# Per-token largest magnitude of a feed-forward layer: by a strided reduction in SBUF, or by transposes into PSUM and a reduction there

**Profile.** One profiled execution on the slowest core, in us unless ns is written; L12 is line 12 of the kernel. 1 busy time (PEld: TensorE's weight loads), 2 busy tenths in 40 slices (PEclk: granted clock), 3 DMA queues, 4 the chain that ended last, 5 costly groups with the idle time before them and its releaser, 6 DMA issues. The chain is left out here.

```text
span 180.8 us, 2239 instructions
## 1 busy us (share of the span) xinstructions
PE 137.0 (76%) x736; PEld 112.2 (62%) x736; DVE 144.9 (80%) x283; ACT 79.7 (44%) x132; POOL 78.2 (43%) x92
## 2 busy tenths in 40 slices
PE   7997998991997999986994895597389644910951
PEld 5885877781774688974662894496289534900930
DVE  0077466899768599786899979979999999799792
ACT  0644700479041533554940374459237354760120
POOL 4001121985045460355291595254658234039290
PEclk9999999999589999999999579579858975675599
DMA  5999990000000000000000000000100001000003
GB/s 178 278 277 405 327 243 3 0 4 0 2 0 0 2 4 0 0 0 0 0 2 0 4 2 0 0 0 23 44 4 0 0 0 55 20 0 0 5 29 99
DMA packets 4568, 9.08 MB, mean 50 GB/s; under 512 B 910, under 2 KB 3340, under 8 KB 4428
## 3 DMA queue, kind: packets, MB, share of 16 engines
q1 hardware_dynamic: 4256, 8.70, 16.0%
q10 hardware_dynamic: 300, 0.23, 0.5%
HBM read 7.71 MB, written 1.21 MB: 49 GB/s over the span
## 5 line engine op out<-in xcount | busy, mean ns | idle before, releaser
L495 PE MATMUL pair<-linT,xT 128*111 128x256 f32 (+1 forms) x132 | 32.7, 404 | 4.0 <-ACT xT L693 3.5
L495 PEld LDWEIGHTS pair<-linT,xT 128*111 128x111 f32 (+1 forms) x132 | 23.8, 185 | 10.6 <-ACT xT L690 4.4
L405 POOL TENSOR_TENSOR z<-x_flat,s_row 128x666 f32<-128x666 f32 (+1 forms) x12 | 17.9, 1526 | 18.1 <-ACT s_row L769 18.1
L728 ACT ACTIVATE y<-pair,cb_sb,cw_sb 128x333 f32<-128x333 f32 (+2 forms) x32 | 17.4, 598 | 16.4 <-PE pair L537 16.4
L537 PE MATMUL pair<-xq_hi,w1T 128*128 128x334 f32 (+2 forms) x64 | 19.7, 399 | 2.3 <-DVE xq_lo L945 2.3
L537 PE MATMUL pair<-xq_lo,w1T 128*128 128x334 f32 (+2 forms) x64 | 17.9, 370 | 0.0
L957 DVE SCALAR_TENSOR_TENSOR y<-pair,cw_sb,y 128x324 f32<-128x324 f32 (+2 forms) x32 | 15.1, 512 | 3.0 <-ACT x_flat L739 2.5
L537 PEld LDWEIGHTS pair<-xq_hi,w1T 128*128 128x128 f32 x64 | 14.6, 261 | 3.0 <-DVE xq_lo L945 2.6
L905 DVE RECIPROCAL krec<-ksum 128x333 f32<-128x333 f32 (+2 forms) x8 | 15.8, 1988 | 0.0
L328 POOL TENSOR_TENSOR rstd<-var,minus_half 111x1 f32<-111x1 f32 x6 | 5.3, 886 | 22.7 <-DVE var L1081 22.7
L537 PEld LDWEIGHTS pair<-xq_lo,w1T 128*128 128x128 f32 x64 | 14.5, 259 | 0.0
(11 more groups left out here) (123 smaller groups left out, 298.3 us busy)
## 6 DMA issues: line engine op xcount, KB each, us to landing
x_flat<-in_x_dram SPq DMA_DIRECT2D x6, 576.0 KB, 11.9
z<-in_L_ffn_w_dram SPq DMA_DIRECT2D x1, 1024.0 KB, 12.5
y<-in_L_ffn_w_dram SPq DMA_DIRECT2D x1, 1024.0 KB, 14.9
out_dram<-o_sb SPq DMA_DIRECT2D x10, 96.0 KB, 1.7
lin_sb<-in_L_tok_W_lin_dram SPq DMA_DIRECT2D x1, 768.0 KB, 5.2
wk_sb<-in_L_attn_Wk_dram SPq DMA_DIRECT2D x1, 256.0 KB, 10.5
wv_sb<-in_L_attn_Wv_dram SPq DMA_DIRECT2D x1, 256.0 KB, 10.6
wq_sb<-in_L_attn_Wq_dram SPq DMA_DIRECT2D x1, 256.0 KB, 10.8
```

The lines of the kernel that those rows point to most:

```text
L405: nc.gpsimd.tensor_tensor(z_of[f][:, 2 * i:2 * i + 2, :], act_of[f][:, 2 * i:2 * i + 2, :], s_row[:, :T[f]].unsqueeze(1).to_broadcast([P, ...
L495: last = nc.tensor.matmul(ps[:n, j % 2, :D], xT[:, k, FIRST[g] * L + t0:FIRST[g] * L + t0 + n], linT[:, k, :], start=(k == 0), stop=(k == ...
L728: nc.scalar.activation(y(f)[:, k, :], pair(("f1", f, i))[:, b, :T[f]], ACT.Identity, bias=cb_sb[:, k:k + 1], scale=cw_sb[:, k, 1:2]).then_ ...
```

**Old kernel.**

- device time, median of 3 runs: 185.34 us (183.24 to 185.82; all: 183.24, 185.34, 185.82)
- span of the profiled execution, first to last instruction: 180.8 us (the profile gives no other time for that execution)
- busy: TensorE matmul / weight load: 137.0 us (76%) / 112.2 us (62%)
- busy: VectorE / ScalarE / GpSimd: 144.9 us (80%) / 79.7 us (44%) / 78.2 us (43%)
- mean granted TensorE clock: 0.868 of full speed
- group 2: the two maxima over chunks, and their merge: 2.41 + 2.45 us, and 0.51 us
- group 3: the two maxima over chunks, and their merge: 1.71 + 1.71 us, and 1.53 us
- final reductions of `hidden_scales`, group 2 / group 3: 0.69 us for three / 0.49 us for two
- VectorE, first tap of group 3's first chunk pair starts: 154.19 us
- ScalarE starts `scale_row` of group 2 / group 3: 159.52 us / 169.00 us

**Computes.**

```python
def act_quant(x):
    scale = 127.0 / jnp.clip(jnp.max(jnp.abs(x), axis=-1, keepdims=True), 1e-05)
    return jnp.clip(jnp.round(x * scale), -128, 127) / scale

h = bit_linear(x, w1)                      # 256 -> 1024, quantised
h = depthwise_conv1d(h.transpose(0, 2, 1), conv_w, conv_b)   # 3 taps along the tokens
h = jax.nn.silu(h.transpose(0, 2, 1))
out = bit_linear(h, w2)                    # act_quant(h) @ weight_quant(w2): 1024 -> 256
```

**Patch.** For groups 2 and 3 VectorE no longer takes the maximum over the eight chunks. Instead TensorE transposes all eight 128-channel chunks of each token tile into a PSUM pair (`ffn_magnitudes`: 24 transposes for group 2's three tiles, 16 for group 3's two; before there were 3 and 2), and VectorE reduces each tile's 1024 values per token from PSUM in one instruction. Groups 0 and 1 keep the old way. The uses `mag` join the ring: group 2's transposes stand before its successor's `ffn_up`, so that `ffn_up` of chunk pairs 1 and 2 of group 3 take the pairs that `mag` 0 and 1 of group 2 used, which count as emptied once all of group 2's magnitudes are read (`am2_ok`). `scale_row` of group 2 moves ahead of `conv_middle` of the last chunk pair, and VectorE's `hidden_scales` of group 2 ahead of group 3's convolution.

```diff
--- before.py
+++ after.py
@@ -72,8 +72,10 @@
     ring = [("lin", 0), ("lin", 1)] + [("x", 0, k) for k in range(KF)]
     ring += tiles("emb", 0) + [("emb01", 1), ("wsum",), ("hnT", 0), ("k", 0)]
     ring += [u for g in range(G) for u in step_uses(g)]
-    ring += [("xqT", G - 1)] + [("f1", G - 1, i) for i in range(KH // 2)]
-    ring += [("scale", G - 2), ("scale", G - 1)] + tiles("f2_", G - 2) + tiles("f2_", G - 1)
+    ring += [("xqT", G - 1)] + [("mag", G - 2, j) for j in range(NT[G - 2])]
+    ring += [("f1", G - 1, i) for i in range(KH // 2 - 1)] + [("scale", G - 2), ("f1", G - 1, KH // 2 - 1)]
+    ring += [("mag", G - 1, j) for j in range(NT[G - 1])] + tiles("f2_", G - 2)
+    ring += [("scale", G - 1)] + tiles("f2_", G - 1)
     pair_of = {key: n % NPAIR for n, key in enumerate(ring)}
     before = {key: ring[n - NPAIR] for n, key in enumerate(ring) if n >= NPAIR}
 
@@ -166,8 +168,6 @@
         y = channels("y", KH, fp32, y_flat[:, :], TM)
         act_h = channels("act_h", KH, fp32, x_flat[:, 2 * KD * TM:(2 * KD + KH) * TM], TM)
         hmax = sb("hmax", [P, TM])
-
-        hmax_a = kv_sb(SIZES.index(max(SIZES)))[:, 0, :]
         amax2 = sb("amax2", [R, NTM])
         amc2 = sb("amc2", [R, NTM])
         inv2 = sb("inv2", [R, NTM])
@@ -225,9 +225,9 @@
         nm1_ok = sem("nm1_ok")
         xTv_ok = sem("xTv_ok")
         busy_ok = sem("busy_ok")
-        tap2_ok, tap2_added, zv_ok, regrouped, gate_ok, hmaxh_ok, down_ok, last_ok = (
+        tap2_ok, tap2_added, zv_ok, regrouped, gate_ok, down_ok, last_ok = (
             sem(n) for n in (
-            "tap2_ok", "tap2_added", "zv_ok", "regrouped", "gate_ok", "hmaxh_ok", "down_ok", "last_ok"))
+            "tap2_ok", "tap2_added", "zv_ok", "regrouped", "gate_ok", "down_ok", "last_ok"))
 
         def roots1(g):
 
@@ -244,6 +244,7 @@
                 "wc01": (h2_ok, two), "wc2": (h2_ok, all_), "xqT": (lo_ok, n + 1),
                 "wsum": (wmean_d, 1), "w1T": (w1T_ok, 1), "w2T": (w2T_ok, 1),
                 "f1": (conv_ok, n * (KH // 2) + key[-1] + 1 if what == "f1" else 0), "scale": (row_ok, n + 1),
+                "mag": (am2_ok, n + 1),
                 "f2_01": (down_ok, two), "f2_2": (down_ok, all_),
             }[what]
 
@@ -548,10 +549,19 @@
 
             def ffn_row(f):
                 pe.wait_ge(rep_ok, f + 1)
-                ps = pair(("scale", f))
+                ps = take(("scale", f)) if f >= G - 2 else pair(("scale", f))
                 for j, (t0, n) in enumerate(TILES[f]):
                     last = nc.tensor.transpose(ps[:, 1, t0:t0 + n], s_rep[:n, j, :], ident[:n, :n])
                 last.then_inc(row_ps, 1)
+
+            def ffn_magnitudes(f):
+                pe.wait_ge(silu_ok, (f + 1) * (KH // 2))
+                for j, (t0, n) in enumerate(TILES[f]):
+                    ps = take(("mag", f, j))
+                    for k in range(KH):
+                        at = (k % 4) * P
+                        last = nc.tensor.transpose(ps[:n, k // 4, at:at + P], act_of[f][:, k, t0:t0 + n], ident[:, :])
+                    last.then_inc(max_ps, 1)
 
             def down_banks(f):
 
@@ -652,11 +662,12 @@
                     project(g + 1, "k", wk_sb, k_ps)
 
             to_channels(G - 1, "xqT", xq, xq_ok, xqT_ps)
-            for i in range(KH // 2):
+            ffn_magnitudes(G - 2)
+            for i in range(KH // 2 - 1):
                 ffn_up(G - 1, i)
-            ffn_max(G - 2)
             ffn_row(G - 2)
-            ffn_max(G - 1)
+            ffn_up(G - 1, KH // 2 - 1)
+            ffn_magnitudes(G - 1)
             banks = down_banks(G - 2)
             down_chunks(G - 2, banks, 0, 3)
             ffn_row(G - 1)
@@ -837,8 +848,8 @@
             silu(G - 1, 0)
             conv_middle(G - 1, 2)
             silu(G - 1, 1)
+            scale_row(G - 2)
             conv_middle(G - 1, 3)
-            scale_row(G - 2)
             silu(G - 1, 2)
             silu(G - 1, 3)
             scale_row(G - 1)
@@ -978,21 +989,17 @@
                     dve.wait_ge(max_ps, f)
                 largest(f, 0, KH, hmax[:, :T[f]]).then_inc(hmax_ok, 1)
 
-            def hidden_max_first(f):
-
-                largest(f, 0, KH // 2, hmax_a[:, :T[f]]).then_inc(hmaxh_ok, 1)
-
-            def hidden_max_second(f):
-                dve.wait_ge(max_ps, f)
-                largest(f, KH // 2, KH, hmax[:, :T[f]]).then_inc(hmaxh_ok, 1)
-                dve.wait_ge(hmaxh_ok, 2 * (f - G + 3))
-                nc.vector.tensor_tensor(hmax[:, :T[f]], hmax[:, :T[f]], hmax_a[:, :T[f]], ALU.max).then_inc(hmax_ok, 1)
-
             def hidden_scales(f):
-                dve.wait_ge(max_ps, f + 1)
-                ps = pair(("scale", f))
+                if f < G - 2:
+                    dve.wait_ge(max_ps, f + 1)
+                    ps = pair(("scale", f))
                 for j, (t0, n) in enumerate(TILES[f]):
-                    last = nc.vector.tensor_reduce(amax2[:n, j:j + 1], ps[:n, 0, j * P:(j + 1) * P], AX.X, ALU.max)
+                    if f < G - 2:
+                        last = nc.vector.tensor_reduce(amax2[:n, j:j + 1], ps[:n, 0, j * P:(j + 1) * P], AX.X, ALU.max)
+                    else:
+                        dve.wait_ge(max_ps, G - 2 + DONE[f] - DONE[G - 2] + j + 1)
+                        mag = pair(("mag", f, j))[:n, :, :].rearrange("p a b -> p (a b)")
+                        last = nc.vector.tensor_reduce(amax2[:n, j:j + 1], mag, AX.X, ALU.max, apply_absolute_value=True)
                 last.then_inc(am2_ok, 1)
                 dve.wait_ge(am2_ok, f + 1)
                 nc.vector.tensor_scalar(amc2[:, :], amax2[:, :], EPS_Q, 1.0 / QMAX, ALU.max, ALU.mult).then_inc(amc2_ok, 1)
@@ -1151,16 +1158,12 @@
             conv_sides(G - 2, 2)
             token_scales(G - 1)
             conv_sides(G - 2, 3)
-            hidden_max_first(G - 2)
             collect_lo(G - 1)
-            hidden_max_second(G - 2)
+            hidden_scales(G - 2)
             conv_sides(G - 1, 0)
             conv_sides(G - 1, 1)
-            hidden_scales(G - 2)
             conv_sides(G - 1, 2)
             conv_sides(G - 1, 3)
-            hidden_max_first(G - 1)
-            hidden_max_second(G - 1)
             quantise_hidden(G - 2, 0, 2)
             hidden_scales(G - 1)
             quantise_hidden(G - 2, 2, KH // 2)
```

**After the run.** Change in run time: +1.1%.

The changed kernel took 184.42 us (median of 20 runs, 183.21 to 186.65), the kernel before 184.06 us beside it (20 runs, 180.13 to 185.82). The ratio is 1.0111, with a 95% interval of 1.0071 to 1.0150. A later comparison of the same two kernels gave 1.0064 (1.0019 to 1.0109). The ratio compares only those runs of a kernel that lie within 1.5% of its fastest, and since the kernel before had one run at 180.13 us in the first comparison, only 4 of its 20 runs lie so close to it (means of the runs so chosen: 1.0115; with that one run left out: 1.002). So the first ratio hangs on a single run, and the medians of all 20 runs lie only 0.2% apart.

A forecast was written before the change was run, and what follows sets the result against it. VectorE was taken to pace the kernel after 148 us. Group 3's scale row 2 us later, with the tail unchanged and a little less for shorter queues, made 1.5 us net: 186.8 us, range 183.0 to 189.8.

The forecast's parts named there:

- VectorE is spared work: VectorE's reductions in groups 2 and 3: 3.8 us in place of 6.1 us, and 2.5 us in place of 5.4 us.
- 24 transposes at the half clock take 5.5 us: Group 2's transposes on TensorE, at granted clock 0.50 and about 0.23 us each, were to take 5.5 us.
- Group 3's first product 3.7 us later: On TensorE, behind group 2's transposes, it was to start at about 155.1 us instead of 151.43 us, at full clock.
- Group 3's convolution ends 2.6 us later, since its last pair follows group 2's scale row: On VectorE, the convolution was to end near 165 us instead of 162.4 us.
- Group 3's transposes are the exposed 3.7 us behind the last activation: Group 3's exposed chain: 3.7 us of transposes and a 1.26 us reduction, instead of 1.71 + 1.53 us and transposes.
- The scale row 2 us later, 1.5 us net at the end: Group 3's scale row at about 171 instead of 169.0 us, tail unchanged; shorter queues leave 1.5 us net.
- With the full clock in both sets of transposes 183.5 us: If TensorE's clock is full in group 2's and group 3's transposes, the delays vanish: 183.5 us; no separate chance given.
- Clearly slower, 190 us, if the clock stays at half through group 3's products: Convolution ends 2 us later still, GpSimd's group 2 scaling runs into the tail: 190 us; slower by over 2%: 0.20.

**Why the prediction was right, and where its terms were off.**

The changed kernel was forecast 1.5 us slower and was 1.19 us slower from the last common step (the last group's variance) to the end; every stretch and start below is counted from that step. The main cause of the loss: group 2's 24 transposes stand in front of group 3's first product and run at a granted clock of 0.50. They took 4.89 us, and the first product started 2.58 us later after the last common step than before. VectorE's savings could not make up for it: it waited 1.06 and 0.48 us for these transposes, and started group 3's convolution 1.77 us later than before. With only group 2 changed, the stretch from the last common step to the end grew by 0.81 us and group 3's convolution ended 1.96 us later; with only group 3 changed the stretch was 0.05 us shorter. With 18 extra matmuls, whose results nothing uses, ahead of these transposes, these ran at 1.00: the changed kernel's first product came 1.74 us earlier, its last products took 0.39 us for two in place of 0.63 us, and its stretch was 1.98 us shorter, 0.79 us below that of the kernel before. The rest of the 1.19 us, 0.38 us, appears only with both groups changed: where the convolution ended that late, group 3's old way was the cheaper one, as its merge came after GpSimd's multiplications and took 0.39 us instead of 1.53 us.

Point by point:

- **VectorE is spared work: right, and of no use.** One reduction of 1024 values was estimated from two shorter ones at 1.26 us and took 1.21 to 1.23 us. But of group 3's saving, 1.53 us was a merge slowed by GpSimd, and with only group 2 changed, so that the merge came after GpSimd's work, it took 0.39 us. VectorE's busy time fell from 144.9 to 142.2 us in a kernel that became slower.
- **24 transposes at the half clock take 5.5 us: 4.89 us.** The unit price of 0.23 us was good (group 3's 16, wholly at 0.50, took 0.235 us each); the last few of the 24 ran while the clock was rising. TensorE ran nothing but transposes from 150.86 us on, and the clock went from 0.50 to 1.00 between 156.0 and 156.5 us, ahead of the first product. The page "TensorE: Matmul & The Clock Gate" of the Trainium skill (Part 4: PE-mode transpose) says that the full clock does not engage for transposes. This trace disagrees, and the measurement decides.
- **Group 3's first product 3.7 us later: 2.58 us.** This term was too large by 1.1 us. The transposes started 6.35 us after the last common step, as forecast (6.38 us); 0.6 us of the error is their price, the rest is that the product began 0.25 us before the last of them ended, where the forecast had put it 0.2 us behind. The products of group 3's second chunk pair did wait for group 2's last magnitude, as forecast, but for only 0.43 us. The products ran at the full clock as forecast, except those of the last pair (0.63 us for two in place of 0.38 us), which stand behind group 2's scale row.
- **Group 3's convolution ends 2.6 us later, since its last pair follows group 2's scale row: 1.93 us.** Right in kind. The early scale row of group 2 does cost VectorE 2.47 us of waiting. Putting it back made the convolution end 2.45 us earlier and brought only 0.20 us at the end, since GpSimd's multiplications and the rounding behind them then came last. So this wait was real and was not what the time hung on.
- **Group 3's transposes are the exposed 3.7 us behind the last activation: right size, half the mechanism.** They took 3.76 us, but another wait just as long stood beside them: leaving 14 of the 16 out brought the scale row only 0.14 us forward and did not shorten the stretch (39.02 against 38.97 us). Beside them VectorE ran two roundings of group 2 that took 3.19 us instead of 0.91 us, since GpSimd was multiplying at the same time (1.60 and 1.67 us for one rounding, 0.50 us alone); in the kernel before they came just after GpSimd's last multiplication. The two paths ended within 0.2 us of each other, and the forecast had only one of them. The page "SBUF — State Buffer" of the Trainium skill (SBUF: two separate sides) describes such a conflict: a VectorE instruction in a mode that uses two ports needs a pair of ports that GpSimd uses too, and whoever comes second waits until the other's instruction has ended. The times fit that, one multiplication of GpSimd being 1.5 us long; the trace does not show who holds the ports.
- **The scale row 2 us later, 1.5 us net at the end: 1.47 us and 1.19 us.** The sum was right within 0.5 us at the scale row and 0.3 us at the end. In part that is luck: the delay of the first product was put 1.1 us too high, but shrank by only 0.65 us up to the end of the convolution where the forecast had 1.1 us, which made up for some of it; and the second path beside group 3's transposes, which the forecast did not have, was no longer than the one it counted. The forecast of 1.5 us on 185.3 us (0.8%) stands against ratios of 1.0111 and 1.0064 and 0.65% by the stretch. The forecast time itself, 186.8 us against a measured 184.42 us, was off for another reason as well: it was built on a median of 3 runs of the kernel before (185.34 us), and the median of 20 was 184.06 us.
- **With the full clock in both sets of transposes 183.5 us, 1.8 us below the kernel before: 2.0 us below by the stretch.** With 48 extra matmuls in three places the changed kernel's stretch was 35.76 us, and its ratio 0.987. They held the clock up for more than the transposes: group 3's last products took 0.39 us for two (0.63 us without them), and the first part of group 2's second product 1.15 us in place of 2.13 us. So how much of the gain is the transposes' own is not shown by this kernel. The same kind of extra matmuls were worth only 0.44 us to the kernel before (an estimated 0.9 us without a wait that they made themselves). Of what is left between the two, group 2's transposes have no shown part: in a variant with group 3's transposes issued chunk by chunk, later rounding and the clock held up, the old way of group 2 gave a stretch of 35.19 us and the new way 35.42 us.
- **Clearly slower, 190 us, if the clock stays at half through group 3's products: it did not.** It rose ahead of the first product, and GpSimd's multiplications of group 2 ended 24.05 us after the last common step against 23.93 us before.

What stays open: the size of the loss in device time. The ratio of the first comparison (1.0071 to 1.0150) lies above the 0.65% of the stretch, but hangs on one run of the kernel before at 180.13 us; the second (1.0019 to 1.0109) agrees with the stretch. The spread between runs ahead of the change (142.78 to 146.06 us at one common step) is larger than the whole effect.

The fastest versions run were the changed kernel with extra matmuls in three places (0.9870, interval 0.9836 to 0.9905) and the one with streamed transposes, later rounding and extra matmuls in four places (0.9896, interval 0.9834 to 0.9958). Which of the two is faster was not settled.

**What to carry to other kernels.**

Work taken off the busiest engine is only worth what the next wait leaves of it: before moving work to TensorE, look up the granted clock in the stretch where it will run, and what stands behind it in TensorE's order. Where TensorE waits ahead of such work, a few extra matmuls can be worth more than the move itself: here 48 of them turned a loss of 0.65% into a gain of 1.1%, both by the stretch. Before counting a slow instruction as a saving, look whether it is slow only because of what runs beside it: the merge that this change removed took 1.53 us beside GpSimd's multiplications and 0.39 us after them. When an earlier result does not reach the end, read the tail again: two kernels here brought the last scale row forward by 0.65 and 1.21 us and ended 0.76 and 0.26 us later, as group 2's second product now stood behind that row and ran mostly at the half clock. With 28 more extra matmuls ahead of the row the second of them took 2.79 us in place of 4.45 us for that product and ended 0.60 us sooner.

**What the runs showed of the hardware.**

- The granted clock rose from 0.50 to 1.00 between 156.0 and 156.5 us in the changed kernel, where TensorE had run only transposes from 150.86 us on.
- 128 by 128 fp32 transposes of 111 tokens took 0.235 us each at a granted clock of 0.50 (16 in 3.76 us) and 0.125 us at 1.00 (16 in 2.00 us).
- A rounding of 128 x 666 values on VectorE took 0.50 us alone and 1.60 to 1.67 us beside GpSimd's multiplications in the changed kernel (up to 1.90 us in others); a merge of two tiles of 128 x 222 values took 1.53 us beside them and 0.39 us after them. VectorE's reduction of 128 x 888 values took 1.71 us beside them, and 1.67 us where they ended midway.
- GpSimd's two multiplications of 128 x 444 values took 2.86 us beside VectorE's two of 2.01 us in the changed kernel, and 3.88 us where VectorE's took 1.14 us and its roundings began beside them.
- Behind idle times of 2.73 and 3.50 us on TensorE ahead of the last scale row the granted clock fell from 1.00 to 0.50, and 24 matmuls took 4.24 and 4.45 us; with the wait filled by extra matmuls the clock stayed at 1.00 and they took 2.79 us.
